# Moving the router and slot arithmetic, the order of the first loads, and the issue of the down weights in a layer kernel

## What was changed

The router's arithmetic and the slot numbers leave the attention steps 10 to 19 and stand between the multiplies of the shared expert's first 14 groups; the rank sums are no longer filler but a group of their own in a free part of bank 7. GpSimd's places of slots follow later. The x tiles 2 and 3 are put between the quarters of V's weights, and the constants are loaded by ScalarE's queue. VectorE evacuates V ahead of the `shift` of a later tile, and ScalarE's order at the start is rearranged. The eight down weight pieces of the second half are issued at tiles 0, 1, 3, 4, 6, 7 and 9 (after piece 0), instead of 0, 2, 4, ... 12. No arithmetic is added or left out.

```diff
--- before.py
+++ after.py
@@ -86,8 +86,6 @@
         out.append((grp, 8))
         if i == 4:
             out.append((("s", it), 1))
-        elif i == 9 and it == 1:
-            out.append((("r",), 1))
     return out
 
 
@@ -271,6 +269,7 @@
     pv_mm, nrm_vec = signal("pv_mm"), signal("nrm_vec")
     at_mm, at_act = signal("at_mm"), signal("at_act")
     o0_mm, o0_vec = signal("o0_mm"), signal("o0_vec")
+    rank_mm = signal("rank_mm")
     g_mm, g_act = signal("g_mm"), signal("g_act")
     u_mm, u_vec = signal("u_mm"), signal("u_vec")
     d_mm, d_vec = signal("d_mm"), signal("d_vec")
@@ -281,6 +280,8 @@
     dsel_act, dsel_vec = signal("dsel_act"), signal("dsel_vec")
     rg_mm, ru_mm, rg_act, ru_vec = signal("rg_mm"), signal("ru_mm"), signal("rg_act"), signal("ru_vec")
     rd_mm, rd_vec = signal("rd_mm"), signal("rd_vec")
+
+    rank_ps = pb[7][:, 320:337]
 
     def fill_bank(key):
         return pb[BANK[key]]
@@ -393,21 +394,13 @@
                     pe.wait_ge(gu_in[f].sem, 16)
                 mm = pe.matmul(bank[:], gu[f][:, 1, i, :], xnT[:, i, 512 * n:512 * (n + 1)],
                                start=(i == 0), stop=(i == 7))
-            elif key[0] == "s":
+            else:
                 it = key[1]
                 pe.wait_ge(ka_pool.sem, ka_pool.at("own", it))
                 pe.wait_ge(q0_vec.sem, q0_vec.at(it))
                 for kt in range(NB):
                     mm = pe.matmul(bank[:, 2 * kt:2 * kt + 2], k_own(it, kt, slice(0, 128)),
                                    Q0z[it % 2][:], start=True, stop=True)
-            else:
-                pe.wait_ge(slot_vec.sem, slot_vec.at("h0b"))
-                pe.wait_ge(set_vec.sem, set_vec.at("ones"))
-                pe.wait_ge(tri_in.sem, 16)
-                pe.matmul(bank[:, 0:16], tri, h0b, start=True, stop=False, skip_group_check=True)
-                for nt in range(NT):
-                    mm = pe.matmul(bank[:, 1 + nt:17], onesb, h0b[:, nt:nt + 1].broadcast_to([128, 16 - nt]),
-                                   start=False, stop=(nt == NT - 1), skip_group_check=True)
             if last:
                 mm.then_inc(fill_mm.sem, fill_mm.tick(*key))
 
@@ -502,9 +495,8 @@
 
         transposes(0)
         transposes(1)
+        transposes(2)
         for nt in range(NT):
-            if nt == 2:
-                transposes(2)
             if 2 <= nt < NT - 1:
                 transposes(nt + 1)
             first_v(nt)
@@ -531,7 +523,19 @@
         turn(NDS - 2)
         pv(NDS - 1)
 
+        def ranks():
+            pe.wait_ge(fill_act.sem, fill_act.at("s", NP - 1))
+            pe.wait_ge(slot_vec.sem, slot_vec.at("h0b"))
+            pe.wait_ge(set_vec.sem, set_vec.at("ones"))
+            pe.wait_ge(tri_in.sem, 16)
+            pe.matmul(rank_ps[:, 0:16], tri, h0b, start=True, stop=False, skip_group_check=True)
+            for nt in range(NT):
+                mm = pe.matmul(rank_ps[:, 1 + nt:17], onesb, h0b[:, nt:nt + 1].broadcast_to([128, 16 - nt]),
+                               start=False, stop=(nt == NT - 1), skip_group_check=True)
+            mm.then_inc(rank_mm.sem, rank_mm.tick("sums"))
+
         def row0_out():
+            pe.wait_ge(slot_vec.sem, slot_vec.at("ranks"))
             pe.wait_ge(fill_act.sem, fill_act.at("s", NP - 1))
             for half in range(2):
                 for kt in range(NB):
@@ -666,6 +670,8 @@
                 turn(NDS - 1)
             if k >= 8:
                 up(k)
+            if k == 5:
+                ranks()
             if k == 7:
                 row0_out()
             if k == 9:
@@ -720,14 +726,14 @@
                                     bank[32 * j:32 * j + 16, 0:128].rearrange("p (a b) -> p a b", a=2))
             return end
 
-        def slots(key):
-            v.wait_ge(fill_mm.sem, fill_mm.at(*key))
+        def slots():
+            v.wait_ge(rank_mm.sem, rank_mm.at("sums"))
             v.wait_ge(slot_vec.sem, slot_vec.at("pay"))
-            v.tensor_copy(left[:, 0:1], fill_bank(key)[:, 16:17])
-            v.tensor_copy(slotf[:, 0, :], fill_bank(key)[:, 0:16])
-            v.tensor_sub(slotf[:, 1, :], cst[:, 25:41], fill_bank(key)[:, 0:16]).then_inc(
-                fill_vec.sem, fill_vec.tick(*key))
-            v.wait_ge(fill_vec.sem, fill_vec.at(*key))
+            v.tensor_copy(left[:, 0:1], rank_ps[:, 16:17])
+            v.tensor_copy(slotf[:, 0, :], rank_ps[:, 0:16])
+            v.tensor_sub(slotf[:, 1, :], cst[:, 25:41], rank_ps[:, 0:16]).then_inc(
+                slot_vec.sem, slot_vec.tick("ranks"))
+            v.wait_ge(slot_vec.sem, slot_vec.at("ranks"))
 
         def take_groups(first, last):
             for i in range(first, last):
@@ -810,8 +816,6 @@
                 v.wait_ge(fill_mm.sem, fill_mm.at(*key))
                 v.tensor_copy(ust[f][:, 512 * n:512 * (n + 1)], fill_bank(key)[:]).then_inc(
                     fill_vec.sem, fill_vec.tick(*key))
-            elif key[0] == "r":
-                slots(key)
 
         def first_v_evac(nt):
             v.wait_ge(v_mm.sem, v_mm.at(nt))
@@ -832,15 +836,21 @@
         stats(1)
         shift(1)
         stats(2)
-        for nt in range(NT):
-            if nt + 2 < NT:
+        shift(2)
+        stats(3)
+        for nt in range(1, NT):
+            if nt == 1:
+                first_v_evac(0)
+                shift(3)
+                stats(4)
+            elif nt + 2 < NT:
+                first_v_evac(nt - 1)
                 shift(nt + 2)
-            if nt >= 1:
+            else:
                 first_v_evac(nt - 1)
-            if nt + 3 < NT:
+            if 2 <= nt < NT - 3:
                 stats(nt + 3)
-            if nt >= 1:
-                first_qk_evac(nt - 1)
+            first_qk_evac(nt - 1)
         first_v_evac(NT - 1)
         first_v_evac(NT)
         first_qk_evac(NT - 1)
@@ -931,16 +941,6 @@
             for key, i, last in STEPS[G][1]:
                 if last:
                     fill_evac(key)
-            if G == 10:
-                router()
-            if G == 16:
-                take_groups(0, 3)
-            elif G == 17:
-                take_groups(3, NG)
-            elif G == 18:
-                group_starts()
-            elif G == 19:
-                slot_numbers()
         normalize(NDS - 1)
 
         def row0_out():
@@ -981,7 +981,19 @@
             v.tensor_add(sto[m % 2], pb[DB[m % 4]][:], xst[m % 2]).then_inc(d_vec.sem, d_vec.tick(m))
 
         for k in range(64):
-            if k == 60:
+            if k == 0:
+                router()
+            elif k == 6:
+                slots()
+            elif k == 10:
+                take_groups(0, 3)
+            elif k == 11:
+                take_groups(3, NG)
+            elif k == 12:
+                group_starts()
+            elif k == 13:
+                slot_numbers()
+            elif k == 60:
                 slot_rows()
             h_mul(k)
             if k == 7:
@@ -1091,6 +1103,8 @@
                 s.activation(P0[0:16, 16, 2 * it:2 * it + 2], fill_bank(key)[0:16, 32:34], AF.Exp,
                              scale=0.125).then_inc(fill_act.sem, fill_act.tick(*key))
 
+        s.dma_start(out=identf, in_=dident).then_inc(ident_in.sem, 16)
+        s.dma_start(out=cst[:], in_=dcst).then_inc(cv_out.sem, 16)
         s.wait_ge(set_vec.sem, set_vec.at("kons"))
         s.activation(warm, kons[:, 0:1], AF.Ln)
         rstd(0)
@@ -1098,18 +1112,21 @@
         s.dma_start(out=bvT, in_=dbv).then_inc(bv_in.sem, 16)
         rstd(1)
         apply(1)
-        for nt in range(NT):
+        xnt_evac(0)
+        xnt_evac(1)
+        rstd(2)
+        apply(2)
+        rstd(3)
+        xnt_evac(2)
+        apply(3)
+        rstd(4)
+        apply(4)
+        rstd(5)
+        for nt in range(3, NT):
             xnt_evac(nt)
-            if nt == 1:
-                rstd(2)
-                apply(2)
-                rstd(3)
-                apply(3)
-            if nt == 2:
-                rstd(4)
-            if 2 <= nt < NT - 2:
+            if nt + 2 < NT:
                 apply(nt + 2)
-            if 2 <= nt < NT - 3:
+            if nt + 3 < NT:
                 rstd(nt + 3)
 
         def turned(c):
@@ -1349,16 +1366,16 @@
         g.wait_ge(pv_mm.sem, pv_mm.at(8 * NP - 1))
         for dh in range(2):
             g.dma_start(out=wo[dh].rearrange("p t d -> p (t d)"), in_=dWo[dh]).then_inc(wo_in.sem, 16)
-        g.wait_ge(slot_vec.sem, slot_vec.at("i"))
-        g.wait_ge(pad_out.sem, 16)
         for f in range(4, 16):
             load_gu(f)
             if f == 6:
                 load_wd(0)
-            if f < 12:
-                place(2 * f - 8)
-                place(2 * f - 7)
-            if f == 14:
+                g.wait_ge(slot_vec.sem, slot_vec.at("i"))
+                g.wait_ge(pad_out.sem, 16)
+            if 6 <= f < 14:
+                place(2 * f - 12)
+                place(2 * f - 11)
+            if f == 15:
```

(20 more changed lines are left out.)

## The computation

```python
xn = layernorm(x)                                  # x: (8, 2048, 1024) f32
Q, K, V = heads(xn @ Wq.T), heads(xn @ Wk.T), heads(xn @ Wv.T)   # 16 heads of 64, biases added
s = where(mask, Q @ K.T * 64**-0.5, -1e9)          # band: key <= query <= key + 128; row 0 and key 0 see all
attn = (softmax(s) @ V) @ Wo.T + bo
logits = xn @ W_router                             # 2 experts, top 1
hard = one_hot(argmax(logits + router_bias)); p = softmax(logits)
w = where(hard > 0.5, hard + p - stop_gradient(p), 0)
y_e = (silu(xn @ Wg[e]) * (xn @ Wu[e])) @ Wd[e]    # 1024 -> 2048 -> 1024
shared = (silu(xn @ Sg) * (xn @ Su)) @ Sd
out = x + attn + sum_e w_e * y_e + shared
```

## Baseline

| | |
|---|---|
| median of 3 runs (lowest to highest) | 1042.48 us (1041.21 to 1045.31) |
| the profiled execution | 1042.97 us, span 1041.4 us |
| PE busy | 992.6 us, 95% of the span |
| DVE, ACT, POOL busy | 42%, 26%, 29% |
| PE busy in 8 to 20, 20 to 30, 30 to 40 us | 6.84 of 12, 5.82 of 10, 9.86 of 10 us |
| DMA share and rate in 8 to 20 us | 1.00, 310 GB/s |
| PE busy in 90 to 450 us (attention) | 352.15 of 360 us |
| PE busy in 500 to 850 us | 350 of 350 us |
| first Q/K group of TensorE after the first four V tiles | begins at 32.20 us |

### One profiled run, no edit

One profiled execution on the slowest core, in us unless ns is written; L12 is line 12 of the kernel. 1 busy time (PEld: TensorE's weight loads), 2 busy tenths in 40 slices (PEclk: granted clock), 3 DMA queues, 4 the chain that ended last, 5 costly groups with the idle time before them and its releaser, 6 DMA issues.

```text
span 1041.4 us, 18988 instructions; the slowest of 8 cores (1034.8 to 1041.4 us)
## 1 busy us (share of the span) xinstructions
PE 992.6 (95%) x6835; PEld 502.5 (48%) x6835; DVE 433.1 (42%) x842; ACT 270.4 (26%) x508; POOL 298.8 (29%) x348
## 2 busy tenths in 40 slices
PE   3999899999999999999999999999999999998995
PEld 2454444555544444444444544465555655543442
DVE  3756676666631221212111111245454554644642
ACT  4654333455521111111011200012222222321210
POOL 3135345565422110000234332121000000165451
PEclk9999999999999999999999999999999999999898
DMA  9591111132039996620345454257667542199341
GB/s 253 170 241 25 22 22 22 21 55 50 3 53 99 97 59 82 106 34 1 93 140 147 132 147 131 82 90 144 102 113 122 102 79 45 31 208 217 101 142 50
DMA packets 33721, 99.81 MB, mean 96 GB/s; under 512 B 7355, under 2 KB 7643, under 8 KB 30944
## 3 DMA queue, kind: packets, MB, share of 16 engines
q0 software_dynamic: 16256, 66.38, 37.5%
q1 hardware_dynamic: 17232, 32.22, 10.0%
q10 hardware_dynamic: 144, 0.00, 0.0%
HBM read 123.45 MB, written 21.27 MB: 139 GB/s over the span
## 4 chain that ended last, share of the span: by engine, by line
PE 87%; DVE 5%; issue 3%; DMA 2%; ACT 1%; POOL 1%; SPq 0%; another core or an unknown queue 0%; DVEq 0%; ACTq 0%; POOLq 0%
PE pb L638 11%; PE pb L628 11%; PE pb L564 11%; PE pb L600 11%; PE pb L575 9%; PE pb L379 9%; PE pb L659 8%; PE pb L597 5%; PE pb L388 3%; PE pb L444 2%; PE pb L347 2%; PE pb L459 1%; PE pb L394 1%; DVE xr L1039 1%; PE pb L498 1%
## 5 line engine op out<-in xcount | busy, mean ns | idle before, releaser
L379 PE MATMUL pb<-xr,e2gu 128*128 128x512 bf16 x512 | 128.0, 382 | 0.0
L564 PE MATMUL pb<-xr,e2gu 128*128 128x512 bf16 x512 | 120.1, 379 | 1.1 <-ACT e3a L1129 0.9
L659 PE MATMUL pb<-xr,hT 128*128 128x512 bf16 (+1 forms) x450 | 104.9, 387 | 7.3 <-DVE xr L1039 7.3
L575 PE MATMUL pb<-xr,e2gu 128*128 128x512 bf16 x448 | 105.8, 379 | 0.0
L1185 ACT ACTIVATE hT<-pb 128x512 bf16<-128x512 f32 (+3 forms) x105 | 44.3, 422 | 231.4 <-PE pb L628 231.4
L974 DVE TENSOR_TENSOR hT<-hT,pb 128x512 bf16<-128x512 bf16 x56 | 38.5, 687 | 150.9 <-PE pb L575 150.8
L1135 ACT ACTIVATE misc<-pb 128x512 bf16<-128x512 f32 (+1 forms) x128 | 68.2, 585 | 113.7 <-PE pb L444 113.7
L1263 POOL TENSOR_TENSOR misc<-misc 128x512 bf16<-128x512 bf16 x64 | 72.4, 1131 | 74.8 <-ACT misc L1135 74.2
L1014 DVE TENSOR_TENSOR hT<-hT,pb 128x512 bf16<-128x512 bf16 (+3 forms) x105 | 48.9, 465 | 107.1 <-PE pb L638 103.9
L981 DVE TENSOR_TENSOR misc<-pb,misc 128x512 f32<-128x512 f32 x32 | 22.1, 691 | 150.2 <-PE pb L600 144.8
L1158 ACT ACTIVATE hT<-pb 128x512 bf16<-128x512 f32 x64 | 38.1, 597 | 166.7 <-PE pb L564 166.6
(11 more groups left out here) (210 smaller groups left out, 1397.4 us busy)
## 6 DMA issues: line engine op xcount, KB each, us to landing
e2gu<-GUs POOLq DMA_DIRECT2D x16, 512.0 KB, 9.7
misc<-x SPq DMA_DIRECT2D x32, 256.0 KB, 3.2
z<-misc SPq DMA_DIRECT2D x32, 256.0 KB, 2.6
e<-GUr POOLq DMA_DIRECT2D x8, 1024.0 KB, 8.9
e2gu<-GUr POOLq DMA_DIRECT2D x8, 1024.0 KB
hT<-x SPq DMA_DIRECT2D x10, 512.0 KB, 5.9
e2gu<-Wqk POOLq DMA_DIRECT2D x8, 512.0 KB, 5.3
e3a<-Dr POOLq DMA_DIRECT2D x8, 512.0 KB, 10.9
```

The source lines that it names most:

```text
L379: mm = pe.matmul(bank[:], wqk[it % 2][:, 0 if kind == "q" else 1, i, :], xnT[:, i, 512 * n:512 * (n + 1)], start=(i == 0), stop=(i == 7))
L564: mm = pe.matmul(pb[GB[k % 4]][:], gu[f % 4][:, 0, td, :], xnT[:, td, 512 * n:512 * (n + 1)], start=(td == 0), stop=(td == 7))
L575: mm = pe.matmul(pb[UB[k % 4]][:], gu[f % 4][:, 1, td, :], xnT[:, td, 512 * n:512 * (n + 1)], start=(td == 0), stop=(td == 7))
L659: mm = pe.matmul(bank[0:n, :], hr[f][:, 128 * t:128 * t + n], down_weights(d, f), start=(f == 0), stop=(f == 15))
```

## Timing with the edit

New time over old: 0.989, so faster.

The changed kernel takes 1033.45 us (median of 10 runs) against 1045.10 us of the kernel before (10 runs); the ratio is 0.989, 95% interval 0.9862 to 0.9918. The profiled execution took 1033.69 us, span 1032.1 us on its slowest core, core 1. The medians differ by 11.65 us and the profiled spans by 9.3 us, where 17.8 us were forecast. In the first six experiments the cores of one die (4 to 7) ran at a granted clock near 0.96, so only the spans of cores 0 to 3 are compared there; times within the opening are read on all eight cores.

What follows compares the result with a forecast made beforehand. The prediction took TensorE, busy 95% of the span, to bound the kernel, so only its idle time could be won: 7.8 + 5.5 + 4.5 = 17.8 us, giving 1024.7 us, range 1019 to 1031 us.

Steps and rivals of the forecast that it cites:

- the switch: End, second half's down weights: last piece issued some 10 us earlier, removing most of TensorE's wait and slow matmuls; 7.8 us.
- attention: Attention stage: router and slot arithmetic moved to where VectorE has slack, ending six TensorE transpose waits of 6.3 us; 5.5 us.
- the opening: Start: third x tile about 5 us ahead, first Q/K group near 27 us rather than 32.20; 4.5 us.
- The rival that the prediction named: Late z rows and stores, router's chain holding TensorE in shared stage: about 1048 us; within 0.5% chance 0.05, slower 0.02.

Runs made afterwards that it cites:

- the first six experiments: Changed kernel with constants first, old opening, or VectorE's shift put back (alone, with constants first); old opening with late constants; pieces alone in kernel before: first Q/K 31.95 to 34.05 us.

## Review

### Why the prediction was wrong, and where it was right

The prediction forecast 1024.7 us from three gains: 7.8 us at the switch to the second half's down weights, 5.5 us in attention and 4.5 us in the opening. The measured time is 1033.45 us, 0.989 of before. Faster was right; the time lies outside the range of 1019 to 1031 us. On the slowest core of the profiled executions the opening lost 2.1 us, attention and the shared stage together gained 8.0 us, and the end gained 3.6 us. Against the forecast that is 6.6 us worse in the opening, 4.2 us worse at the end and 2.5 us better in attention.

**The opening is the step that failed, and the largest part of the miss.** The prediction argued that bringing the third x tile some 5 us forward would end the first V tile near 20 us, let the next three follow without a gap and bring the first Q/K group from 32.2 to near 27 us. The tile's statistics did begin earlier, at 14.9 instead of 18.0 us (medians of 8 cores), but the first V tile ended at 25.4 us and the first Q/K group began at 34.35 us instead of 32.15 us.

The main cause is that TensorE had not been idle while it waited for the third tile: before the change it did the first two V tiles in that time, from 15.2 to 20.4 us on core 3. In the changed kernel this work is not done early. TensorE's program now puts the third tile's transposes ahead of V, and they begin at 21.3 us, only 0.8 us earlier than before, since constants that land late and ScalarE's order hold the tile up. So the first V matmul starts at 22.1 instead of 15.2 us, and TensorE's busy time between 8 and 20 us is 2.02 us (core 1) where it was 6.84 us (core 3). Nor does TensorE's old order help with the new order of loads, since two x tiles now pass the last quarter of V's weights. Its cast begins at 19.95 instead of 16.20 us (the prediction priced this at 3 us and took it as harmless), and no V tile can end before it. With the constants and VectorE's order put back, the first V tile ran from 19.8 to 22.9 us. With TensorE's old order as well, it began at 15.5 us, but stood before the last quarter (2.69 us on core 3) and still ended at 22.9 us; the first Q/K group then began at 36.55 us. In a kernel that differs from that one in nothing but the order of the loads it began at 32.70 us, 3.85 us earlier.

Putting back the constants and VectorE's order removed the whole loss of 2.2 us (31.95 us), but brought no gain on the 32.15 us of the kernel before. So the earlier third tile was worth nothing, where the first Q/K group was forecast 5.2 us earlier. Whether the loads alone, undone in the changed kernel, would have gained is not shown.

**A cost it left out.** It said nothing of the constants' move to ScalarE's queue. They land near 9 us instead of 3 us, and VectorE's program stands at them. With them put back alone, the first Q/K group begins at 33.00 us: 1.35 us. In the old opening the same late constants cost nothing (31.95 us), since there the third x tile is last. Putting back VectorE's order gave 0.3 us alone, within the spread, and 1.05 us once the constants were early. The shares of the opening therefore do not add; what each costs depends on what ends last.

**Attention was right and a little small.** The waits of TensorE's transposes for VectorE's normalisation fell from 6.3 to 0.5 us. With the opening put back as before, the stage takes 245.95 instead of 253.05 us, 7.1 us. The shared stage, where the router's arithmetic and the rank sums now stand, is 0.4 us longer, which leaves 6.7 against 5.5 us forecast.

**The switch was right in mechanism, and its size was not reached on the core that sets the time.** The wait of 5.2 us and the slow 15 matmuls behind it (6.20 instead of 3.40 us) are gone. VectorE's copy still waits about 2.2 us for a transfer, but TensorE no longer waits for the copy. The median core's routed down stage shortened by 6.95 us against 7.8 us. From slowest core to slowest core it was 3.6 us: a copy two groups later starts about 3 us later than on an undisturbed core (VectorE idle for 5.62 instead of 2.56 us before it), TensorE waits 3.2 us and its next 15 matmuls take 6.22 us. With the earlier pieces alone in the old kernel this late copy came on cores 1 and 3 as well, and routed down took 123.3 us there against 118.6 us on an undisturbed one. In the changed kernel it is 124.5 against 118.6 us. What releases that copy late is open: the trace names only `remote`, another core or a queue that it does not know, and VectorE and ScalarE start within 0.05 us of each other. The kernel before has such copies too, so the new issue of the pieces is not their cause. Which cores have them does not hang on the kernel alone: on one other chip cores 5 and 7 had them (idle for 5.60 and 5.55 us), and cores 0 to 3 had none. No run took them away.

The rival that the prediction named, late z rows or a held-up shared stage, did not come: the shared stage grew by 0.4 us, and the z rows ended none of TensorE's waits.

### What to carry to other kernels

When a transfer is put forward in a saturated queue, name what it passes, and price the consumer of that too: while an engine waits for tile 3 it may be living on what you push back. Undo the parts of a bundled change alone and together. Late constants cost nothing in the old opening and 1.35 us in the new one, and the order that holds the first V tile back is still 4.6 us better than the old one once the loads are changed. And read a stage on the slowest core as well as the median one: here the end gave 6.95 us to the median core and 3.6 us to the one that counts.

### What the runs showed of the hardware

A small load on a queue of its own is not early by that. The constants, first on ScalarE's queue at 1.05 and 1.50 us, landed at 8.2 to 9.6 us on the eight cores, beside x tiles and weights issued at the same time on the other queue; at the head of that other queue they landed at 3.0 to 3.6 us. Between 2.5 and 9.1 us core 1 moved 288 packets of ScalarE's queue, 0.16 MB in all, and 394 packets of the other, 1.47 MB: about as many packets, but a ninth of the bytes. The second queue earned no precedence, and the constants came 5 to 6 us later for it. The Trainium skill, "DMA: Bandwidth & Descriptors", section "Queues, rings and completion order", says that each DMA engine takes turns between the queues that have work for it, a packet at a time; by these packet counts the trace agrees.

The same V tile of eight 512-column matmuls took 1.89 us in steady flow, and 3.58 us at the start of the kernel, in a stretch in which TensorE had stood again and again for V's quarters (2.69 us for the last). Its matmuls start 421 ns apart there (3.37 us to the next group, divided by 8), against 216 ns (1.72 us by 8) in steady flow. That is the pace of 1.2 GHz against 2.4 GHz, although the profile gives 1.00 as the granted clock of both stretches. At the end of the changed kernel the profile shows it too: 3.2 us of waiting were followed by 15 matmuls in 6.22 us at a granted clock of 0.53, against 3.40 us at 1.00 a few tiles before. There the wait of 3.2 us cost another 2.8 us behind it. The Trainium skill, "TensorE: Matmul & The Clock Gate", section "Wait — 56ns, not 53.3ns?", gives 426.7 and about 215.7 ns between starts at those two clocks for this width; the trace agrees, within 6 ns.
